# Turning the experts' gathered rows with transposing DMAs instead of TensorE transposes

## The edit

The transposes and the copy to `xgT` go. SP issues a transposing DMA from `xg` to one of two `xgT` buffers, in its program of V loads, ahead of the load of the step for which it is due; it first waits for the gather and, from the third tile, for the product that last read that `xgT` buffer. A gather into `xg` now waits for the transposing DMA that read it. An expert tile has two groups instead of three, and the groups are spaced one and a half steps apart instead of 15/16. The second `xgT` buffer takes the place of small statistics tiles, which move to fixed addresses inside it.

```diff
-    NGR = 3 * NCT
+    NGR = 2 * NCT
...
-        xgT = at("xgT", [128, D], BF16, 221)
+        xgT = [at("xgT0", [128, D], BF16, 221), at("xgT1", [128, D], BF16, 17.75)]
...
             def group_step(n):
-                return EST + (n * 15) // 16
+                return EST + (n * 3) // 2
...
+                def x_trans(ct):
+
+                    sy.wait_ge(ld_xg[ct % 2], 16 * (ct // 2 + 1))
+                    if ct >= 2:
+                        sy.wait_ge(pe_y, 2 * ct - 2)
+                    if ct == 1:
+                        sy.wait_ge(dv_p, 1)
+                    sy.dma_start(xgT[ct % 2][:].rearrange("p (c s) -> p c s", c=NDC),
+                                 xg[ct % 2][:], transpose=True).then_inc(ld_t[ct % 2], 16)
+
+                n_t = 0
                 for jj in range(G):
                     s, h = divmod(jj, HP)
+                    if n_t < NCT and jj + 16 >= group_step(2 * n_t) - 2:
+                        x_trans(n_t)
+                        n_t += 1
...
+                for ct in range(n_t, NCT):
+                    x_trans(ct)
...
                 def x_gather(ct):
                     if ct >= 2:
-                        g.wait_ge(pe_x, ct - 1)
+                        g.wait_ge(ld_t[ct % 2], 16 * (ct // 2))
...
                 def g_evict(n):
-                    ct, k = divmod(n, 3)
-                    if k == 0:
-                        s_.wait_ge(pe_x, ct + 1)
-                        s_.activation(xgT[:], pLb, Act.Copy).then_inc(ac_xg, 1)
-                    else:
-                        s_.wait_ge(pe_y, 2 * ct + k)
-                        if k == 1 and ct >= 2:
-                            s_.wait_ge(st_y[ct % 2], 16 * (ct // 2))
-                        s_.activation(ys[ct % 2][:, (k - 1) * 512:k * 512], pL[:],
-                                      Act.Copy).then_inc(ac_y, 1)
+                    ct, h = divmod(n, 2)
+                    s_.wait_ge(pe_y, n + 1)
+                    if h == 0 and ct >= 2:
+                        s_.wait_ge(st_y[ct % 2], 16 * (ct // 2))
+                    s_.activation(ys[ct % 2][:, h * 512:(h + 1) * 512], pL[:],
+                                  Act.Copy).then_inc(ac_y, 1)
...
                 def group(n):
-                    ct, k = divmod(n, 3)
-                    if k == 0:
-                        t_.wait_ge(ld_xg[ct % 2], 16 * (ct // 2 + 1))
-                        if ct >= 1:
-                            t_.wait_ge(ac_y, 2 * ct)
-                        else:
-                            t_.wait_ge(dv_p, 1)
-                        for dc in range(NDC):
-                            tr = t_.transpose(pLb[:, dc * 128:(dc + 1) * 128],
-                                              xg[ct % 2][:, dc * 128:(dc + 1) * 128],
-                                              identb[:])
-                        tr.then_inc(pe_x, 1)
-                        return
-                    h = k - 1
+                    ct, h = divmod(n, 2)
                     t_.wait_ge(ld_w[ct % 2][h], 16 * (ct // 2 + 1))
-                    t_.wait_ge(ac_xg, ct + 1)
-                    if 2 * ct + h > 0:
-                        t_.wait_ge(ac_y, 2 * ct + h)
+                    t_.wait_ge(ld_t[ct % 2], 16 * (ct // 2 + 1))
+                    if n > 0:
+                        t_.wait_ge(ac_y, n)
+                    else:
+                        t_.wait_ge(dv_p, 1)
                     for dc in range(NDC):
-                        mm = t_.matmul(pL[:], xgT[:, dc * 128:(dc + 1) * 128],
+                        mm = t_.matmul(pL[:], xgT[ct % 2][:, dc * 128:(dc + 1) * 128],
                                        wx[ct % 2][h][:, dc * 512:(dc + 1) * 512],
                                        start=(dc == 0), stop=(dc == NDC - 1))
                     mm.then_inc(pe_y, 1)
```

More of the change, by code:

```diff
@@ L90, in build_nc @@
         cq = sb("cq", [128, NT], F32)
[L91 to L97, removed]
         mx = sb("mx", [128, 2], F32)
         linv = sb("linv", [128, 2], F32)
-        gmx = sb("gmx", [128, NT], F32)
+        mv = at("mv", [128, 2 * NT], F32, 17.75)
+        rstd = at("rstd", [128, NT], F32, 18)
+        a1 = at("a1", [128, NT], F32, 18.125)
+        nb = at("nb", [128, NT], F32, 18.25)
+        gmx = at("gmx", [128, NT], F32, 18.375)
+        gd = at("gd", [128, NT * E], F32, 18.5)
+        bs = at("bs", [128, 2 * 12], F32, 19.5)
+        lnv = at("lnv", [128, 4], F32, 19.625)
         KT = at("KT", [128, NDC * S], BF16, 20)
@@ L215, in build_nc @@
         pe_r = sem("pe_r")
-        pe_x = sem("pe_x")
+        ld_t = [sem(f"ld_t{p}") for p in range(2)]
         pe_y = sem("pe_y")
-        ac_xg = sem("ac_xg")
         ac_y = sem("ac_y")
@@ L237, in build_nc @@
             pMb = pM[:].bitcast(BF16)
-            pLb = pL[:].bitcast(BF16)
             KT_v = KT[:].rearrange("p (c s) -> p c s", c=NDC)
@@ L507, in _ @@
                 for ct in range(NCT):
-                    if n_o < NQS and group_step(3 * ct + 2) >= 16 * n_o + 43:
+                    if n_o < NQS and group_step(2 * ct + 1) >= 16 * n_o + 43:
                         o_add(n_o, ct)
```

## The program it belongs to

```python
xn = layernorm(x)                                  # x: (8, 4096, 1024)
Q, K, V = xn @ Wq.T + bq, xn @ Wk.T + bk, xn @ Wv.T + bv
attn = softmax(Q @ K.T / 32) @ V
chosen = argmax(xn @ gate_w.T)                     # one of 8 experts for each row
ffn = xn + (xn @ expert_w[chosen].T)               # top-1 expert
out = x + attn + ffn
```

## Baseline

| | before |
|---|---|
| median of 3 runs | 1472.32 us (1466.74 to 1575.53) |
| the profiled execution's own time | 1471.14 us |
| its span on the slowest core | 1469.6 us |
| spans of the eight cores | 1450.1 to 1469.6 us |
| TensorE matmul busy | 1348.8 us (92%) |
| VectorE busy | 937.6 us (64%) |
| ScalarE busy | 619.1 us (42%) |
| GpSimd busy | 314.2 us (21%) |
| chain that ended last, by engine | TensorE 58%, DMA 22%, VectorE 7% |

### Profiler output for the unedited kernel

One profiled execution on the slowest core, in us unless ns is written; L12 is line 12 of the kernel. 1 busy time (PEld: TensorE's weight loads), 2 busy tenths in 40 slices (PEclk: granted clock), 3 DMA queues, 4 the chain that ended last, 5 costly groups with the idle time before them and its releaser, 6 DMA issues.

```text
span 1469.6 us, 25699 instructions; the slowest of 8 cores (1450.1 to 1469.6 us)
## 1 busy us (share of the span) xinstructions
PE 1348.8 (92%) x8888; PEld 834.0 (57%) x9042; DVE 937.6 (64%) x1323; ACT 619.1 (42%) x905; POOL 314.2 (21%) x350
## 2 busy tenths in 40 slices
PE   3999788998999999999999999989799999999893
PEld 1444334457666666666666666656465666666441
DVE  1399767936699999999998984434343444443441
ACT  1456445533344434434444334334243444344350
POOL 5011110000101111011110113242332434343441
PEclk9899999999899999999999999999999999999997
DMA  9949999545888897898894755887959788887985
GB/s 174 247 162 212 199 200 210 176 128 133 248 185 224 198 235 203 202 244 184 217 227 120 187 156 127 214 199 193 232 136 231 176 244 208 220 210 176 270 193 117
DMA packets 86206, 287.17 MB, mean 195 GB/s; under 512 B 16701, under 2 KB 16957, under 8 KB 81984
## 3 DMA queue, kind: packets, MB, share of 16 engines
q0 software_dynamic: 47328, 154.72, 49.7%
q1 hardware_dynamic: 38752, 130.80, 29.9%
HBM read 279.42 MB, written 95.94 MB: 255 GB/s over the span
## 4 chain that ended last, share of the span: by engine, by line
PE 58%; DMA 22%; DVE 7%; DVEq 4%; issue 3%; ACT 3%; POOL 2%; ACTq 0%; POOLq 0%; SPq 0%
PE pS L1113 23%; PE pB L1131 11%; PE pA L1131 10%; DMA s_xnb<-xnb 8%; DMA out<-ys,perm_u 7%; PE pL L1196 7%; DMA xr<-x 3%; DVE junk L544 3%; DMA out<-o_sb 3%; DVEq L594 2%; PE pS L1040 2%; PE pB L1022 1%; PE pA L1022 1%; PE pL L1185 1%; DVEq L543 1%
## 5 line engine op out<-in xcount | busy, mean ns | idle before, releaser
L1113 PE MATMUL pS<-qb,KT 128*128 128x256 bf16 x4096 | 491.7, 274 | 1.0 <-ACT qt_sb L896 1.0
L1113 PEld LDWEIGHTS pS<-qb,KT 128*128 128x128 bf16 x4096 | 400.3, 98 | 89.9 <-issue 2.6
L951 ACT ACTIVATE ring<-pS 128x512 f32<-128x512 f32 x256 | 152.9, 597 | 419.5 <-PE pS L1113 419.4
L1131 PE MATMUL pB<-vr,pr 128*128 128x512 bf16 x996 | 300.1, 381 | 4.3 <-ACT o_sb L968 2.9
L1131 PE MATMUL pA<-vr,pr 128*128 128x512 bf16 x937 | 287.7, 381 | 10.1 <-DMA vr<-s_V 4.8
L615 DVE TENSOR_TENSOR em<-em,ring 128x1024 f32<-128x1024 f32 x96 | 117.7, 1226 | 232.1 <-ACT ring L951 228.7
L960 ACT ACTIVATE pr<-ring,consts 128x512 bf16<-128x512 f32 x256 | 182.2, 714 | 0.2 <-DVE ring L587 0.2
L544 DVE SCALAR_TENSOR_TENSOR junk<-gx,mv,gwb 128x1024 bf16<-128x1024 f32 x128 | 159.4, 1283 | 26.2 <-ACT ring L951 19.6
L1131 PEld LDWEIGHTS pB<-vr,pr 128*128 128x128 bf16 x1024 | 99.8, 98 | 126.7 <-issue 8.9
L1196 PE MATMUL pL<-wx,xgT 128*128 128x512 bf16 x616 | 150.6, 386 | 22.7 <-ACT ys L979 17.5
L544 DVE SCALAR_TENSOR_TENSOR junk<-xr,mv,gwb 128x1024 bf16<-128x1024 f32 x128 | 159.4, 1283 | 6.1 <-issue 0.4
(11 more groups left out here) (139 smaller groups left out, 1001.7 us busy)
## 6 DMA issues: line engine op xcount, KB each, us to landing
vr<-s_V SPq DMA_DIRECT2D x180, 512.0 KB, 7.6
s_w<-ewl POOLq DMA_DIRECT2D x32, 512.0 KB, 14.7
gx<-x POOLq DMA_DIRECT2D x32, 512.0 KB, 7.2
out<-gx POOLq DMA_DIRECT2D x32, 512.0 KB, 6.0
out<-o_sb POOLq DMA_DIRECT2D x32, 512.0 KB, 10.8
xr<-x POOLq DMA_DIRECT2D x28, 512.0 KB, 24.4
s_xnb<-xnb SPq DMA_DIRECT2D x32, 256.0 KB, 10.6
s_V<-vt SPq DMA_DIRECT2D x16, 512.0 KB, 7.2
```

What stands on the lines that cost most here:

```text
L951: s_.activation(ring_p(gi), pS[gi % 2][:], Act.Copy).then_inc(ac_c, 1)
L1113: mm = t_.matmul(pS[gi % 2][:, kk * 256:(kk + 1) * 256], KT_v[:, dc, k * 128:(k + 1) * 128], qb[s % 2][:, dc * 256:(dc + 1) * 256], start= ...
L1131: mm = t_.matmul(pO[q][:, h * 512:(h + 1) * 512], p[:, kk * 256 + q * 128:kk * 256 + (q + 1) * 128], vr[v_place[j]][:, o:o + 512], start=( ...
```

## Forecast, written ahead of the run

TensorE was taken to bound the expert stretch, DMA engines close behind. 1472 - 25 saved + 8 for respacing gave 1455 us; some 20 us for transposes made 1476 us likeliest, range 1450 to 1550 us.

## On the chip

New time over old: 1.0325, so slower.

| | before | after |
|---|---|---|
| median | 1470.98 us (4 runs, 1466.74 to 1575.53) | 1516.15 us (4 runs, 1509.19 to 1521.51) |
| ratio | | 1.0325, 95% interval 1.0289 to 1.0361 |
| the profiled execution's own time | 1471.14 us | 1518.14 us |
| its span on the slowest core | 1469.6 us | 1516.6 us |
| spans of the eight cores | 1450.1 to 1469.6 us | 1488.0 to 1516.6 us |

The kernel is 3.25% slower. All of it arises in the expert stretch: on core 0 the first expert product starts at 897.8 us before and 896.9 us after, the last one 57 us later than before. On the chips of the experiments the clock was lowered on some cores in most executions, of the kernel before too, so that beside each median stands the fastest core of each execution, and a ratio is of the executions without a die lowered so.

The account below looks back on a forecast made before the run.

Parts of the forecast that it names:

- the side of it that was given a chance of 0.40: Whole kernel: slower by over 2%, chance 0.40; within 2% had 0.53, faster by over 2% had 0.07.
- contention-free sum of 1455 us: Whole kernel without DMA contention: 1472 us, minus 25 for removed TensorE work, plus 8 for respacing.
- What is saved: Expert stretch: 312 PE transposes, 23.8 us busy and 2.9 us idle, go; gain 24 to 27 us, ScalarE copies nothing.
- What the respacing costs: End of expert stretch: last half moves from step 268 to 275, exposing a ys scatter before the last add; 7 to 10 us.
- What a transpose costs: SP's queue before V loads: about 10 us each, some 12 us of delay free; half a microsecond a tile, some 20 us.
- the time that the DMA engines had left: Expert stretch: the DMA engines were said to have only a sixth to a quarter of their time left.
- The chain through the output add: Every fifth expert tile: the output add holds up the gather that the transpose waits for, and with it SP's queue.
- The slower rival: Transposes well over 12 us make V loads and expert weights late, 2 to 3 us each per tile: about 1560 us.

## Review

### Why the prediction was right and where it was wrong

The main cause: a transposing DMA of 256 KB is a transfer of 1024 packets of 256 bytes, and where GpSimd's queue is busy it lands as late as 30 us after its issue (14.6 to 22.9 us in the stalls of the slowest core), so that TensorE, which the kernel is bound by in the expert stretch, waits 55 to 75 us for turned rows. With a plain copy of the same bytes in its place (rows left unturned, everything else as changed) the waits fell from a mean of 64 to 16 us and the fastest core of an execution from 1483 to 1424 us, 22 us below the 1446 us of the kernel before. So the change without its slow transfer would have gained; the transfer costs 59 us by the fastest cores, 52 us by the medians of whole executions. Some 48 us of it are waits; the rest fits the lower clock after a stall, at which TensorE spends 65 us of the expert stretch with transposes and 12 us with plain copies.

*The time.* The forecast was 1476 us, no change, 1450 to 1550 us. It was 1516 us: inside the range, but on the side of it that was given a chance of 0.40, and 61 us above the contention-free sum of 1455 us, where 20 had been charged. That it lies inside is owed to a wide range; the mechanism that the forecast named for a slow outcome, V loads and weights coming late, is not the one that came.

*What is saved.* The forecast put the TensorE work saved at 24 to 27 us and nothing for ScalarE. With plain copies the kernel is 22 us below the kernel before, close to that, but two terms that were left out nearly cancel in it: TensorE's waits for ScalarE before the expert products (10 to 22 us on the eight cores of the kernel before, mean 14) are all but gone, and 16 us of waits for the copies have come. So the agreement is in part luck, and the saved work was not measured by itself.

*What the respacing costs.* The forecast charged 7 to 10 us, because the last expert half falls on the step of the last product with V, and said that a tile had 3.2 steps before. Both were wrong: three groups of 15/16 step are 2.8 steps, so that the pace became slower, not faster, and the kernel before with three steps a tile measured 0.9952 of its time (0.9898 to 1.0006). The term is zero or a small gain.

*What a transpose costs: the step that failed.* The forecast said that "a transpose of about 10 us just fits". It took the landing of the gather of the same size as a price, and half a microsecond a tile as the toll. The median was not far off (7.8 us). But a kernel does not wait for the median: one transfer in five (58 of 312) is on the engines for 8 us or more, TensorE stalls 7 to 14 times on each core, 4 to 8 us in the mean and 17 at the longest, and runs a spell at the lower clock after a long stall (eight matmuls 3.57 us, against 1.89). The price also left out SP's instruction that issues the transfer: 2.5 us in the mean and up to 21.6 us for a transpose, 0.48 us for a plain copy. And the time that the DMA engines had left was read too high: shares of 0.78 and 0.87 leave an eighth to a good fifth, not a sixth to a quarter. The mis-sized term is 20 us charged against 59 us measured.

*The chain through the output add.* The forecast named the output add, which holds up the gather, as one reason of lateness, and the trace of the changed kernel seems to show just that: scatter, add, gather, transpose of 16.54 us, product. It is not the cause. With the adds sent to a tensor of their own, so that nothing waited for them, SP's waits for the gathers fell from a mean of 110 to 59 us a core, yet the waits for turned rows were 64 to 96 us and the fastest cores at 1488 us; and with plain copies the same chain stood and cost little. The place in the chain where the time is spent is the transfer, not the waits before it.

*The slower rival.* The forecast's way to 1560 us was V loads and expert weights arriving late behind the transposes. In the changed kernel TensorE waits for the turned rows instead; for V it waits on one core alone, 1.3 us, and for weights on none. Only where no product waits for the transposes do V loads come late: 39 transposes nobody reads, added to the kernel before, cost about 26 us (fastest cores 1472 against 1446 us), with waits of 4 to 25 us for V and of 3 to 14 us for gathered rows on each core.

*Packets or turning.* Plain copies cut into the same 1024 pieces of 256 bytes (two issues a tile) took 1462 us on the fastest cores with mean waits of 43 us: 38 of the 59 us come with the pieces alone. The other 21 us came with the turning: the transposes' packets hold the engines 2.47 us a transfer, copies in equal pieces 1.19 us. Why a turning packet is held longer when other traffic runs was not tried and stays open. The two kinds of copies ran on different chips, on which the kernel before had fastest cores of 1446 and 1447 us; the changed kernel's own executions belong to another measurement, in which the profiled execution of the kernel before had 1450 us, so that a few microseconds of the 59 and of the 21 are uncertain.

### What to carry to other kernels

Price a DMA by the number and size of its packets and by what the other queues do at that time, not by its bytes: from first packet to last, 256 KB in 128 packets never took more than 7.2 us here, in 1024 packets up to 17 us, turned up to 23 us, beside the same kind of traffic. Before moving work from a full engine to the DMA engines, look at their share in that very stretch; here, at 0.8 to 0.9, the median landing of the other transfers hardly moved, and the late tail of the new ones decided. To tell a hop from its form, put a plain copy of the same bytes in its place: that one run split a plausible chain from the real cause.

### What the runs showed of the hardware

A transposing DMA from SBUF to SBUF made 1024 packets of 256 bytes out of 256 KB and kept the 16 engines busy 2.47 us in the mean, where the plain copy kept them 0.69 us; the first one on the slowest core, with no packet of the V loads and none of 2 KB or more of GpSimd's queue starting between its own, landed in 3.1 us. The Trainium skill says in "Advanced Engine Details and Errata", section "X-Bar Transpose (TRN2)", that "TRN2 transpose DMAs are as fast as regular DMAs"; here they were not, neither by engine time (2.47 against 0.69 us) nor by the kernel's (1483 against 1424 us), and the measurement decides. The two come close only at their quickest, 0.93 against 0.83 us from first packet to last.

While other queues are busy the turning packets are themselves served more slowly: 23 ns in the mean in transfers that took under 2 us, 71 to 74 ns in those over 12 us. Plain packets of the same size stay at 18 to 22 ns throughout, however long the transfer takes.
